# Attention in units of one key tile, with two places for scores

**Profiler page.** One profiled execution on the slowest core, in us unless ns is written; L12 is line 12 of the kernel. 1 busy time (PEld: TensorE's weight loads), 2 busy tenths in 40 slices (PEclk: granted clock), 3 DMA queues, 4 the chain that ended last, 5 costly groups with the idle time before them and its releaser, 6 DMA issues.

```text
span 2619.5 us, 33238 instructions; the slowest of 8 cores (2594.4 to 2619.5 us)
## 1 busy us (share of the span) xinstructions
PE 1639.0 (63%) x10259; PEld 793.9 (30%) x10259; DVE 1859.3 (71%) x1695; ACT 1202.4 (46%) x1566; POOL 1222.3 (47%) x565
## 2 busy tenths in 40 slices
PE   0213677676766412577866656656648888874999
PEld 0211334343333211233322222222213343342444
DVE  4897999999999799233169898887747777772111
ACT  0274666655455234233257777778733333331000
POOL 4455888888888555100034444444424445441000
PEclk9955887878888755689878788898879999997999
DMA  3215010050100223765123333333353111104332
GB/s 82 65 49 123 23 33 27 23 97 17 33 25 25 80 49 68 113 117 110 28 65 85 85 85 97 94 93 87 81 143 127 61 61 61 45 30 104 140 136 98
DMA packets 214926, 194.26 MB, mean 74 GB/s; under 512 B 113889, under 2 KB 177954, under 8 KB 214754
## 3 DMA queue, kind: packets, MB, share of 16 engines
q1 hardware_dynamic: 191968, 182.56, 25.4%
q0 software_dynamic: 20912, 8.72, 2.9%
q10 hardware_dynamic: 1874, 0.87, 0.1%
HBM read 136.27 MB, written 56.16 MB: 73 GB/s over the span
## 4 chain that ended last, share of the span: by engine, by line
PE 28%; DVE 24%; ACT 13%; issue 11%; DVEq 9%; DMA 5%; POOL 5%; SPq 3%; ACTq 1%; POOLq 0%
DVE h_s L744 9%; PE ps L1351 7%; ACT prob L1211 7%; PE ps L1448 6%; DVE q_r L816 4%; DVEq L813 3%; POOL hc_s L758 2%; PE ps L1138 2%; POOL q_w L825 2%; PE ps L1452 2%; PE ps L987 2%; DVEq L1246 2%; DVE q_am L784 2%; DVEq L399 2%; SPq L1090 2%
## 5 line engine op out<-in xcount | busy, mean ns | idle before, releaser
L758 POOL TENSOR_TENSOR hc_s<-h_s,C_b 128x1024 bf16<-128x1024 f32 x256 | 549.6, 2147 | 131.3 <-DVE h_s L744 105.3
L1211 ACT ACTIVATE prob<-ps,shf_s 128x1024 bf16<-128x1024 f32 (+1 forms) x320 | 312.6, 1032 | 152.3 <-PE ps L1138 80.0
L674 ACT ACTIVATE dA_s<-delta_b,w_acol 128x1024 bf16<-128x1024 bf16 x256 | 291.3, 1141 | 136.2 <-DVE h_s L744 135.2
L825 POOL TENSOR_TENSOR q_w<-q_r,q_ns 128x1024 bf16<-128x1024 bf16 (+1 forms) x132 | 245.1, 1857 | 232.9 <-DVE q_r L816 232.9
L582 PE MATMUL ps<-diag,uT_s 128*128 128x128 bf16 x2048 | 187.4, 245 | 211.0 <-DVE h_s L744 208.8
L816 DVE SCALAR_TENSOR_TENSOR q_r<-q_sq,q_v 128x1024 bf16<-128x1024 f32 (+1 forms) x132 | 284.2, 2153 | 19.9 <-issue 1.5
L744 DVE TENSOR_TENSOR_SCAN h_s<-dA_s,carry,ps 128x1024 f32<-128x1024 bf16 x128 | 289.6, 2323 | 8.4 <-PE ps L582 8.0
L744 DVE TENSOR_TENSOR_SCAN h_s<-dA_s,ps 128x1024 f32<-128x1024 bf16 x128 | 282.8, 2264 | 15.6 <-PE ps L582 14.4
L797 POOL TENSOR_TENSOR q_v<-w_stage,q_rs 128x1024 f32<-128x1024 f32 (+1 forms) x68 | 148.9, 2190 | 241.4 <-DVE q_rs L789 241.4
L582 PEld LDWEIGHTS ps<-diag,uT_s 128*128 128x128 bf16 x2048 | 147.5, 110 | 335.8 <-issue 332.9
L812 DVE SCALAR_TENSOR_TENSOR q_v<-q_sq,q_v 128x1024 f32<-128x1024 f32 (+1 forms) x132 | 173.5, 1314 | 69.1 <-ACT q_sq L805 69.1
(11 more groups left out here) (161 smaller groups left out, 2808.4 us busy)
## 6 DMA issues: line engine op xcount, KB each, us to landing
w_stage<-w_gate SPq DMA_DIRECT2D x22, 512.0 KB, 3.9
w_stage<-w_up SPq DMA_DIRECT2D x22, 512.0 KB, 4.0
hq_t<-hq_scr SPq DMA_DIRECT2D x16, 704.0 KB, 4.2
hq_scr<-hT SPq DMA_DIRECT2D x80, 128.0 KB, 1.8
xa<-x SPq DMA_DIRECT2D x16, 512.0 KB, 7.2
C_b<-c_scr SPq DMA_DIRECT2D x32, 256.0 KB, 9.4
xp_s<-x SPq DMA_DIRECT2D x16, 512.0 KB, 4.7
x_scr<-xp_s SPq DMA_DIRECT2D x16, 512.0 KB, 3.3
```

What stands on the lines that cost most here:

```text
L674: act.activation(slot(t["dA_s"], s % 3, HF), slot(t["delta_b"], u % 2, HF), Act.Exp, scale=t["w_acol"][:, dc * 16 + n:dc * 16 + n + 1]).th ...
L758: pool.tensor_tensor(slot(P.t["hc_s"], s % 5, HF), slot(P.t["h_s"], s % 3, HF), slot(P.t["C_b"], n, HF), Alu.mult).then_inc(P.sem("sc_hc"), 1)
L825: pool.tensor_tensor(blocks(slot(P.t["q_w"], k % 3, 1024)[:, 0:w], w), blocks(slot(P.t["q_r"], k % 2, 1024)[:, 0:w], w), ns, Alu.mult).the ...
L1211: act.activation(slot(P.t["prob"], (2 * V + hh) % 4, 1024).rearrange("p (j m) -> p j m", j=2)[:, :, lo:512], P.bank(2 * hh, 2).rearrange(" ...
```

**Old kernel.**

| what | value |
|---|---|
| time, median of 3 runs | 2621.31 us (2617.71 to 2621.86) |
| profiled execution: its own time | 2624.04 us |
| profiled execution: span of its slowest core (core 4) | 2619.5 us |
| PE busy | 1639.0 us (63%) |
| DVE busy | 1859.3 us (71%) |
| ACT busy | 1202.4 us (46%) |
| POOL busy | 1222.3 us (47%) |
| mean granted clock of TensorE, core 4 | 0.832 of full speed |
| attention stage, first to last score matmul | 1321.6 to 1928.0 us of the span |

**Task.**

```python
# layer 1
xn = _layernorm(x)
x = x + _L1_attn_ref(xn, ...) + _L1_ffn_ref(xn, ...)

# attention
scores = jnp.einsum('bhqd,bhkd->bhqk', q, k) / math.sqrt(D_HEAD)      # n = 2048, D_HEAD = 64
causal = jnp.tril(jnp.ones((n, n), dtype=bool))
scores = jnp.where(causal[None, None], scores, -jnp.inf)
attn = jax.nn.softmax(scores, axis=-1)
out = jnp.einsum('bhqk,bhkd->bhqd', attn, v)
...
# feed-forward: each weight goes through this, too
scale = jnp.max(jnp.abs(xb), axis=-1, keepdims=True) / 6.0            # xb: blocks of 16
idx = jnp.searchsorted(_MID, jnp.abs(xb / scale))
q = _GRID[idx] * jnp.sign(xb / scale) * scale
```

**Patch.** A unit becomes one key tile of both heads: two score banks, two exps of up to 512 columns, four products. There are 320 units in place of 160. Units take turns between banks 0 and 1 and banks 2 and 3; the scores of V wait for the exps of V - 2, and the products of V - 2 are issued behind the scores of V. `prob` has eight places of 512 columns in place of four of 1024. On the diagonal, each key tile starts at its own first query (512, 384, 256 and 128 columns are left), where before a pair started at column 0 or 256; the mask is added to 128 columns of each tile, where it was added to 128 or 256. A group's sums are copied out after the second unit of the next group, before after the first. The pieces keep their places in proportion.

```diff
--- before.py
+++ after.py
@@ -1096,7 +1096,7 @@
 
 def unit0(g):
     c, dc = g // 8, g % 8
-    return 8 * c * (c + 1) + dc * 2 * (c + 1)
+    return 16 * c * (c + 1) + dc * 4 * (c + 1)
 
 
 def pieces_upto(g):
@@ -1120,60 +1120,61 @@
 
 
 def att_units(g):
-    return [(unit0(g) + kp, kp) for kp in range(2 * (g // 8 + 1))]
-
-
-def att_score(P, pe, g, V, kp):
+    return [(unit0(g) + kt, kt) for kt in range(4 * (g // 8 + 1))]
+
+
+def first_query(c, kt):
+
+    return 128 * max(0, kt - 4 * c)
+
+
+def att_score(P, pe, g, V, kt):
 
     t = P.t
     c, dc = g // 8, g % 8
-    if V >= 1:
-        pe.wait_ge(P.sem("at_exp"), 2 * V)
-    lo = 256 if kp == 2 * c + 1 else 0
-    diag = kp >= 2 * c
-    for j in range(2):
-        kt = 2 * kp + j
+    if V >= 2:
+        pe.wait_ge(P.sem("at_exp"), 2 * V - 2)
+    lo = first_query(c, kt)
+    diag = kt >= 4 * c
+    for hh in range(2):
+        r = slice(64 * hh, 64 * hh + 64)
+        mm = pe.matmul(P.bank(2 * (V % 2) + hh)[:, lo:512], t["kT"][r, dc * T + kt * 128:dc * T + (kt + 1) * 128],
+                       t["qT"][r, dc * T + c * 512 + lo:dc * T + (c + 1) * 512], start=True, stop=not diag)
+    if diag:
         for hh in range(2):
-            r = slice(64 * hh, 64 * hh + 64)
-            mm = pe.matmul(P.bank(2 * hh + j)[:, lo:512], t["kT"][r, dc * T + kt * 128:dc * T + (kt + 1) * 128],
-                           t["qT"][r, dc * T + c * 512 + lo:dc * T + (c + 1) * 512], start=True, stop=not diag)
-    if diag:
-        for j in range(2):
-            for hh in range(2):
-                mm = pe.matmul(P.bank(2 * hh + j)[:, lo:lo + 128 * (j + 1)], t["c_identb"][:],
-                               t["c_mneg"][:, 128 * (1 - j):256], start=False, stop=True)
+            mm = pe.matmul(P.bank(2 * (V % 2) + hh)[:, lo:lo + 128], t["c_identb"][:], t["c_mneg"][:, 128:256],
+                           start=False, stop=True)
     mm.then_inc(P.sem("at_score"), 1)
 
 
-def att_av(P, pe, g, V, kp):
+def att_av(P, pe, g, V, kt):
 
     t = P.t
     c, dc = g // 8, g % 8
     pe.wait_ge(P.sem("at_exp"), 2 * V + 2)
-    if kp == 0 and g >= 1:
+    if kt == 0 and g >= 1:
         pe.wait_ge(P.sem("at_taken"), g)
-    lo = 256 if kp == 2 * c + 1 else 0
+    lo = first_query(c, kt)
     for b in range(2):
-        for j in range(2):
-            for hh in range(2):
-                prob = slot(t["prob"], (2 * V + hh) % 4, 1024)[:, j * 512 + lo:(j + 1) * 512]
-                at = (2 * kp + j) * 1024 + (2 * dc + hh) * 64
-                w = t["v_s"][:, at:at + 64] if b == 0 else t["c_ones128"][:, 0:64]
-                mm = pe.matmul(P.bank(4 + b)[64 * hh:64 * hh + 64, lo:512], w, prob,
-                               start=(kp == 0 and j == 0), stop=(kp == 2 * c + 1 and j == 1))
+        for hh in range(2):
+            prob = slot(t["prob"], (2 * V + hh) % 8, 512)[:, lo:512]
+            at = kt * 1024 + (2 * dc + hh) * 64
+            w = t["v_s"][:, at:at + 64] if b == 0 else t["c_ones128"][:, 0:64]
+            mm = pe.matmul(P.bank(4 + b)[64 * hh:64 * hh + 64, lo:512], w, prob,
+                           start=(kt == 0), stop=(kt == 4 * c + 3))
     mm.then_inc(P.sem("at_av"), 1)
 
 
 def att_tensor(P, pe):
     units = [(g, u) for g in range(32) for u in att_units(g)]
     at = att_places()
-    for V in range(len(units) + 1):
+    for V in range(len(units) + 2):
         if V < len(units):
-            g, (_, kp) = units[V]
-            att_score(P, pe, g, V, kp)
-        if V >= 1:
-            g, (_, kp) = units[V - 1]
-            att_av(P, pe, g, V - 1, kp)
+            g, (_, kt) = units[V]
+            att_score(P, pe, g, V, kt)
+        if V >= 2:
+            g, (_, kt) = units[V - 2]
+            att_av(P, pe, g, V - 2, kt)
         for p in at.get(V, ()):
             if 2 <= p < N_PIECES + 2:
                 q_turn(P, pe, QW + p - 2, pw(p - 2), P.bank(6 + p % 2))
@@ -1183,7 +1184,7 @@
 
     at = {}
     for g in range(32):
-        steps, n = piece_steps(g), 2 * (g // 8 + 1)
+        steps, n = piece_steps(g), 4 * (g // 8 + 1)
         for k, p in enumerate(steps):
             at.setdefault(unit0(g) + k * n // len(steps), []).append(p)
     return at
@@ -1191,7 +1192,7 @@
 
 def att_take(P, act, g):
 
-    act.wait_ge(P.sem("at_av"), unit0(g) + 2 * (g // 8 + 1))
+    act.wait_ge(P.sem("at_av"), unit0(g) + 4 * (g // 8 + 1))
     if g >= 2:
         act.wait_ge(P.sem("at_norm"), g - 1)
     act.copy(slot(P.t["av_s"], g % 2, 1024), P.bank(4, 2)).then_inc(P.sem("at_taken"), 1)
@@ -1201,17 +1202,17 @@
     at = att_places()
     for g in range(32):
         c = g // 8
-        for V, kp in att_units(g):
-            lo = 256 if kp == 2 * c + 1 else 0
+        for V, kt in att_units(g):
+            lo = first_query(c, kt)
             act.wait_ge(P.sem("at_score"), V + 1)
-            if V >= 2:
-                act.wait_ge(P.sem("at_av"), V - 1)
+            if V >= 4:
+                act.wait_ge(P.sem("at_av"), V - 3)
             for hh in range(2):
                 h = 2 * (g % 8) + hh
-                act.activation(slot(P.t["prob"], (2 * V + hh) % 4, 1024).rearrange("p (j m) -> p j m", j=2)[:, :, lo:512],
-                               P.bank(2 * hh, 2).rearrange("p (j m) -> p j m", j=2)[:, :, lo:512], Act.Exp,
-                               bias=P.t["shf_s"][:, c * 16 + h:c * 16 + h + 1], scale=0.125).then_inc(P.sem("at_exp"), 1)
-            if kp == 0 and g >= 1:
+                act.activation(slot(P.t["prob"], (2 * V + hh) % 8, 512)[:, lo:512], P.bank(2 * (V % 2) + hh)[:, lo:512],
+                               Act.Exp, bias=P.t["shf_s"][:, c * 16 + h:c * 16 + h + 1],
+                               scale=0.125).then_inc(P.sem("at_exp"), 1)
+            if kt == 1 and g >= 1:
                 att_take(P, act, g - 1)
             for p in at.get(V, ()):
                 if 1 <= p < N_PIECES + 1:
```

**Estimate beforehand.** The prediction took DVE's floor of about 540 us in the attention stage as the next bound, closely followed by ACT at 528. Regaining about 28 of 68.5 us gave 2621 - 28 = 2593 us, 2568 to 2618 eight times in ten.

**Outcome.** Run time went down by 0.81%.

The kernel after took 2602.69 us (median of 4 runs) where the kernel before took 2621.59; the ratio is 0.9919, with a 95% interval of 0.9892 to 0.9946. All ratios here leave out runs that a lower clock on one die had made clearly longer, while medians are over all runs, so where the two disagree the ratio is to be read.

The account below looks back on a forecast made before the run.

Parts of the forecast that it names:

- The second place removes ACT's round trip for scores: Attention stage: ACT's exps wait 152.2 us for scores, making its squares late for DVE; a second place removes that round trip.
- Halved exps cost ACT 70 us, which takes it to 528 us busy, below DVE: Attention stage: shorter exps add 50 us off the diagonal and 20 us on it; ACT's busy time rises from 457.6 us.
- DVE's floor is 540 us, its busy time before and its gaps: Attention stage: DVE's 505.6 us busy plus most of 34 us of short gaps between dependent instructions is the next bound.
- Two engines so evenly loaded won't run free of waits, so 28 of 68.5 us are regained: Attention stage: DVE and ACT keep some waits, as PE still stops for POOL's pieces; about 28 us of DVE's wait regained.
- The first 66 us hardly gain, since DVE is dense there: Start of the attention stage: DVE is already densely busy in the first 66 us, so little is gained there.
- Slower if PE, standing behind POOL's pieces, keeps ACT idle in full (2656 us): Attention stage: ACT's idle time stays, about half of 70 us of extra exps shows: 2656 us; slower had chance 0.12.

**Why the prediction was right, and which term was too small.**

The main cause: in the attention stage DVE, which quantizes weight pieces there, waited 68.5 us for squares that ACT brought late, because ACT stood waiting for scores. The second place for scores lets ACT go on; DVE's wait fell by 36.4 us, DVE's own instructions became 15.8 us longer, and the stage went from 606.8 to 587.2 us on the same core. All eight cores show it: DVE's wait was 68.5 to 72.0 us before and 30.8 to 46.1 us after, its busy time 502.1 to 505.6 and 513.5 to 523.2 us. The kernel took 2602.69 us, ratio 0.9919 (0.9892 to 0.9946). The forecast was 2593 us, 2568 to 2618, with faster as the likeliest.

- *The second place removes ACT's round trip for scores.* Right, and shown: ACT's idle time before exps fell from 152.2 to 90.5 us, and with the second place alone undone the kernel took 2733.93 us, DVE waiting 211.8 us for squares. That is worse than before the change. The round trip then comes once for each small unit: ACT waited for scores 227 times, 219.5 us, where before the change it waited 113 times, 152.2 us. The granted clock of that stage was lower too, 0.54, and its share in the loss isn't parted from this.
- *Halved exps cost ACT 70 us, which takes it to 528 us busy, below DVE.* The size was off: exps grew by 50 us and ACT's busy time by 41 us, from 457.0 to 498.0 (the rows that the forecast added up come to 457.5, not 457.6). The price was taken from mean durations, 690 and 1117 ns, but two exps back to back overlap a little: 256 exps of 1117 ns would be 286 us, and the group was busy for 272.0. ACT's other instructions overlap with their neighbours, too: the groups add up to 482 us before and 534 after. This erred to the slow side.
- *DVE's floor is 540 us, its busy time before and its gaps.* This is the step that failed, and it erred to the fast side. The busy time of DVE is not a constant of its work. In seven kernels with the same 470 DVE instructions in this stage, each time on the same core, the less DVE waited, the longer its instructions were:

| kernel | DVE's wait for squares, us | DVE busy, us | stage, us |
|---|---|---|---|
| after, one place for scores | 211.8 | 474.1 | 725.8 |
| before | 68.5 | 505.6 | 606.8 |
| after, sums copied out one unit earlier | 54.8 | 515.4 | 603.2 |
| after, diagonal starts of before | 43.1 | 515.5 | 592.6 |
| after | 32.1 | 521.3 | 587.2 |
| after, most products of prob and ones left out | 22.9 | 526.6 | 583.5 |
| after, attention on 128 columns | 0.5 | 533.5 | 564.6 |

From before to after, 15.8 of the 36.4 us that the wait gave up came back as longer instructions, 43%. The kernel after shows the same without any edit: on core 1 DVE waited 46.1 us and was busy for 513.5, on core 4 it was 32.1 and 521.3. The last row is the floor, 565 us. By this floor a faster ACT could give back 42 us over before, not 67, and the change took 20 of it.

- *Two engines so evenly loaded won't run free of waits, so 28 of 68.5 us are regained.* The reason holds. With DVE's and POOL's work on pieces cut to 128 columns the stage took 542.5 us, with the attention cut to 128 columns 564.6 us; together they need 587.2 us. The figure of 28 was a choice and not a sum, and it counted waiting alone: 36 us of waiting went, and 20 us of time. That the forecast came within 10 us is partly luck: ACT's price was too high by 29 us and DVE's floor too low by 25, and the two pull opposite ways.
- *The first 66 us hardly gain, since DVE is dense there.* Right in size: from the first exp to the first exp of the second eight groups it was 66.3 us before and is 67.9 after. The reason was another: DVE was busy for 57.0 of these 66.3 us, a smaller share than in the next two stretches, but it had waited only 4.0 of its 68.5 us for squares there, and 41.6 us in the last 240 us of the stage.
- *Slower if PE, standing behind POOL's pieces, keeps ACT idle in full (2656 us).* It did not come: PE's wait for POOL's pieces fell from 80.3 to 64.2 us, and ACT's idle time by 62 us.

Two parts of the change were not weighed one by one. The trimmed diagonal is worth little: with the old starts the ratio was 0.9935 (0.9913 to 0.9958), about 4 us, which the intervals don't part from none. The later copy of a group's sums, which the forecast doesn't mention, is needed for most of the gain: with it alone put back after the first unit, the stage took 603.2 us, 16 us more than after the change and 3.6 us less than before. The ratio was 1.0009 (0.9964 to 1.0054); five of its seven runs took 2610.3 to 2616.0 us, two over 2642. There ACT stands 58.8 us until PE has finished the old group's products; after the change PE stands 75.5 us for ACT's copy, and PE, busy for 412 of 587 us, has the room. So the longest new wait of the profile is not a loss; removed in this way it costs 16 us. These values don't add up to the gain: each part was taken away with the others left in.

PE's lower granted clock (0.82 before, 0.76 after over the stage; PE busy 372.9 and 412.2 us although it has fewer columns) was a suspect for the rest. With most of the products of prob and ones left out, the stage was 3.7 us shorter; but the granted clock fell further, to 0.61, and PE was still busy for 400.3 us, so what a PE of full clock would bring stays open.

**What to carry to other kernels.**

When an engine waits for another, the time that it waits can be more than a faster supplier gives back (here 36 us of waiting went and 20 us of time), and the engine's busy time before isn't its floor: measure the floor by making the other job thin and leaving every instruction in place (here 565 us where the sum of rows said 540). A second buffer pays in full only if the in-order engine that it frees doesn't run at once into the next wait; look where in its order the next hand-over stands (here one unit earlier took away 16 of 20 us). A new long wait on the engine with room to spare can be the price of a shorter one on the engine that counts.

**What the runs showed of the hardware.**

DVE's rounding and POOL's dividing hold each other up. Two pieces in the kernel after, first DVE's instructions in order of time (start, us, what), then POOL's:

```profile
1579.08 1.16 DVE L812 SCALAR_TENSOR_TENSOR q_v<-q_sq,q_v 128x1024 f32<-128x1024 f32 x1
1580.39 2.72 DVE L816 SCALAR_TENSOR_TENSOR q_r<-q_sq,q_v 128x1024 bf16<-128x1024 f32 x1
...
1587.84 1.40 DVE L812 SCALAR_TENSOR_TENSOR q_v<-q_sq,q_v 128x1024 f32<-128x1024 f32 x1 [1.82 <-ACT q_sq L805]
1589.38 1.22 DVE L816 SCALAR_TENSOR_TENSOR q_r<-q_sq,q_v 128x1024 bf16<-128x1024 f32 x1
...
1579.37 2.66 POOL L797 TENSOR_TENSOR q_v<-w_stage,q_rs 128x1024 f32<-128x1024 f32 x1 [4.23 <-DVE q_rs L789]
...
1586.22 1.93 POOL L797 TENSOR_TENSOR q_v<-w_stage,q_rs 128x1024 f32<-128x1024 f32 x1 [0.98 <-DVE q_rs L789]
```

In the first piece POOL starts dividing at 1579.37, while DVE is in the first step of a rounding until 1580.24, and takes 2.66 us in place of 1.93. DVE starts the second step at 1580.39, POOL is done at 1582.03, and DVE ends at 1583.11, 1.08 us later; alone, as in the second piece, the step takes 1.22 us. So DVE seems to stand still until POOL is done. In the second piece DVE had to wait 1.82 us for the square, POOL's dividing was nearly over by then, and both ran at full speed but for 0.24 us. This is how a wait for ACT turns into a longer instruction of the same engine when the square comes early.

The sums over the stage fit this. In the order of the seven kernels of the table above, the two steps of a rounding took 176.2, 204.3, 210.2, 211.7, 217.2, 223.1 and 229.5 us for the 60 pieces of 1024 columns. POOL's dividing lengthened, too, from 2138 ns on average in the first of them to 2596 in the last, though not in each one between. DVE's maximum, which reads one tile, took 1208 to 1210 ns in all seven.

The Trainium skill, "SBUF — State Buffer", section "Who interferes with whom", says that a DVE instruction with two SBUF inputs contends with a GpSimd instruction that reads SBUF, that the ports they share are an exclusive lock, and that the order of issue decides which of the two is blocked. The trace agrees to within 0.14 us: both steps read two SBUF tiles, and 2.72 us is 1.64 us of rest of POOL's instruction and 1.08 us of DVE's own, 1.22 alone.
